# Half key projections moved into wider slots of the first expert loop, and the placing of tokens moved to GpSimd

## What was changed

Slots of the first expert loop take 168 rows in place of 140. In each of its eight slots half a key projection is made (one of the two halves of keys 2 to 5), behind the first product of the slot; its high, rest, middle and low parts are made beside the slot. The loop is unrolled. The loads of key stacks 0 and 1 leave the loop for the place behind it. Keys 6 and 7 are made between the loop and the attention, the last queries in batch 1, and no keys within the attention steps. Queries of the first pair are split and stored in halves. In the attention the two steps without a score are 13 and 17 (they were 4 and 5), the routing comes one or two steps later, score banks rotate over three from batch 3 on (before: from batch 6), and eleven VectorE instructions of the placing go to GpSimd, as twelve. TensorE runs more fillers (`keep_clock`) before and behind the attention steps. GpSimd no longer waits for its last scatter at the end.

```diff
-    CAP = int(1.25 * B * T / NE)
+    CAPS = (int(1.5 * B * T / NE), int(1.25 * B * T / NE))
-    HOPS, HOPS2 = 7, 9
+    HOPS, HOPS2 = 7, 7
-    SPLITS = [("k", 0), ("k", 1), ("q", 0), ("k", 2), ("q", 1), ("k", 3), ("q", 2), ("k", 4), ("k", 5), ("q", 3), ("k", 6), ("k", 7)]
+    SLOT_KEYS = range(2, 6)
+    SPLITS = ([("k", 0), ("k", 1)] + [("j", 2 * b + o) for b in SLOT_KEYS for o in range(2)]
+              + [("h", 0), ("h", 1), ("k", 6), ("q", 1), ("k", 7), ("q", 2), ("q", 3)])
...
-        TWO_BANKS = 6 * NH
+        TWO_BANKS = 3 * NH
+        NO_SCORE = (13, 17)
+        def upcoming(i):
+            if i in NO_SCORE:
+                return None
+            return divmod(AHEAD + i - sum(s < i for s in NO_SCORE), NH)
...
@@ sync @@
             for s in range(2, NE):
...
-                if b < 2:
-                    sp.wait_ge(S[f"k_saved{b}"], 16)
-                    load_key_stack(b, g)
+                if s in (4, 6):
+                    store_keys(s // 2)
...
             overflow(0)
+            for b in range(2):
+                sp.wait_ge(S[f"k_saved{b}"], 16)
+                for g in range(DC):
+                    load_key_stack(b, g)
+            for b in (4, 5):
+                store_keys(b)
...
@@ gpsimd @@
+            def place_hot(b):
+                pool.wait_ge(R[1]["step"], b * HOPS2 + 4)
+                pool.tensor_tensor(hot16[:], hot[:, 0], hot[:, 1], ALU.add).then_inc(R[1]["hot"], 1)
+                pool.tensor_scalar(topf[:], topi[:, 0:2], float(CAPS[1]), None, ALU.mult).then_inc(R[1]["place"], 1)
+            def place_weight(b, u):
+                for c in range(2):
+                    pool.tensor_copy(xrow[c][u][:, D:D + 1], tokid[:, b:b + 1])
+                pool.wait_ge(R[1]["step"], b * HOPS2 + 5)
+                for c in range(2):
+                    pool.tensor_tensor(xrow[c][u][:, D + 1:D + 2], wexp[:, c:c + 1], rb[:, 0:1], ALU.mult)
+            def place_row(b, u):
+                pool.wait_ge(R[1]["step"], b * HOPS2 + 7)
+                pool.wait_ge(R[1]["place"], 4 * b + 1)
+                pool.tensor_tensor(ra[:], topf[:], rs[:], ALU.add)
+                pool.tensor_scalar(keep[:], rs[:], float(CAPS[1]), FAR, ALU.is_ge, ALU.mult).then_inc(R[1]["place"], 1)
+                pool.wait_ge(R[1]["place"], 4 * b + 2)
+                pool.tensor_tensor(ra[:], ra[:], keep[:], ALU.add).then_inc(R[1]["place"], 1)
+                pool.wait_ge(R[1]["place"], 4 * b + 3)
+                pool.wait_ge(R[1]["row2"], b + 1)
+                pool.tensor_copy(pos[u][:], ra[:]).then_inc(R[1]["row"], 1)
...
@@ gpsimd, each batch @@
                 if late:
                     rsqrt(3, b - 1)
+                if late:
+                    place_hot(b - 1)
                 if early:
                     max_parts(b + 1, 0)
                 if late:
+                    place_weight(b - 1, 1 - u)
+                    place_row(b - 1, 1 - u)
                     scatter(b - 1, 1 - u)
+                    place_seen(b - 1)
...
@@ tensor, first expert loop @@
+                    for s in range(NE):
+                        u = s % 2
+                        slot_up(0, s, u, s // 2, s - 1 if s else None)
+                        if s + 1 < NE:
+                            slot_tokens(0, s + 1, 1 - u, (s + 1) // 2)
+                        slot_keys(s)
+                        slot_down(0, s, u, s // 2)
...
@@ tensor, attention steps @@
-                    if b in (1, 2, 4):
-                        n = (4, 5, None, 7)[b - 1]
-                        if i == 0:
-                            keys(n, 0)
-                        if i == 6:
-                            keys(n, 1)
-                    if b == 3:
+                    if b == 1:
                         if i == 0:
                             queries_turn(3)
                         if i == 3:
                             queries(3)
-                        if i == 8:
-                            keys(6, 0)
-                        if i == 13:
-                            keys(6, 1)
...
@@ tensor, behind the attention steps @@
+            keep_clock(2)
+            out_tokens(B - 1, 1)
+            pe.wait_ge(S["h_rinv"], B)
+            keep_clock(1, 5)
+            out_turn(B - 1, 1)
+            keep_clock(2, 5)
+            out_project(B - 1, 1)
+            keep_clock(12, 5)
+            choice_turn(B - 1, 1)
+            keep_clock(2, 5)
+            choice_logits(B - 1, 1)
+            keep_clock(10, 5)
+            choice_ranks(B - 1, 1)
+            keep_clock(34, 5)
```

More of the change, by code:

```diff
@@ L27, in build_program @@
     QUAD = P // HW
-    CAP = int(1.25 * B * T / NE)
-    HC = CAP // 2
+    CAPS = (int(1.5 * B * T / NE), int(1.25 * B * T / NE))
+    HALF = [n // 2 for n in CAPS]
+    WIDE, HIGH = max(CAPS), max(HALF)
     N_OVER = 6
-    STRIDE = 8 * CAP
+    STRIDE = 8 * CAPS[0]
     RW = D + 4
@@ L191, in build_program @@
         S = {n: sem(n) for n in (
-            "passed", "consts_made", "consts_step", "chain", "empty_made", "hide_made",
+            "passed", "consts_made", "consts_step", "chain", "made",
             "wk_in", "wv_in", "w0_in", "wqo_in", "small_in", "len_in", "x_in0", "x_in1", "x_in2", "x_in3",
@@ L233, in build_program, with nth_split, key_bank, query_bank @@
         w2_src = [A[f"L{k}_down"].rearrange("e p c d -> p e c d") for k in range(2)]
[L234 to L246, removed]
-        Q_BANK = (5, 1, 2, 2)
-        TWO_BANKS = 6 * NH
+        slots = [t[0:NE * r].rearrange("(e r) d -> e r d", e=NE)[:, 0:n].rearrange("e (p g) d -> p e (g d)", g=2)
+                 for t, r, n in zip(tok_rows, (STRIDE, CAPS[1]), CAPS)]
+        def nth_split(kind, b):
+            return SPLITS.index((kind, b)) + 1
+        def key_bank(b, o):
+            return bank[6 + o if b in SLOT_KEYS else JOB_BANKS["k", b][o]]
+        PARTS = len(SPLITS)
+        Q_BANK = (5, 1, 2, 2)
+        def query_bank(p, o):
+            if p == 0:
+                return bank[(5, 7)[o]][:, 0:2 * T]
+            return bank[Q_BANK[p]][:, o * 2 * T:(o + 1) * 2 * T]
+        TWO_BANKS = 3 * NH
         def score_bank(n):
@@ L299, in store_queries @@
             def store_queries(p):
-                sp.wait_ge(S["part_l"], nth_split("q", p))
-                sp.dma_start(q_parts[p].rearrange("i c u p t -> p (i c u) t"),
-                             qparts[p % 2].rearrange("p i c (u t) -> p (i c u) t", u=2)).then_inc(S[f"q_saved{p % 2}"], 16)
+                for o in range(DC):
+                    sp.wait_ge(S["part_l"], nth_split("q", p) if p else nth_split("h", o))
+                    saved = S["q_half"] if p == o == 0 else S[f"q_saved{p % 2}"]
+                    sp.dma_start(q_parts[p, o].rearrange("i u p t -> p (i u) t"),
+                                 qparts[p % 2][:, o].rearrange("p i (u t) -> p (i u) t", u=2)).then_inc(saved, 16)
             def load_key_stack(b, g):
@@ L338, in _ @@
                 load_weights(n, "wqo_in")
-            sp.wait_ge(S["empty_made"], 1)
-            blank = empty[:].rearrange("p g d -> p (g d)")
+            sp.wait_ge(S["made"], 2)
+            blank = [empty[0:n].rearrange("p g d -> p (g d)") for n in HALF]
             def empty_slots(k):
                 for e in range(2, NE):
-                    sp.dma_start(slots[k][:, e], blank).then_inc(S[f"emptied{k}"], 16)
+                    sp.dma_start(slots[k][:, e], blank[k]).then_inc(S[f"emptied{k}"], 16)
                 if k:
-                    sp.dma_start(out[B * T:].rearrange("(p g) d -> p g d", g=2), empty[:, :, 0:D]).then_inc(S["emptied1"], 16)
+                    sp.dma_start(out[B * T:].rearrange("(p g) d -> p g d", g=2), empty[0:HALF[1], :, 0:D]).then_inc(S["emptied1"], 16)
             empty_slots(0)
@@ L359, in load_tokens @@
             def load_tokens(k, s, u):
-                sp.dma_start(xtok[u][:].rearrange("p g d -> p (g d)"), at(slots[k], s)).then_inc(F[k][f"x_in{u}"], 16)
+                sp.dma_start(xtok[u][0:HALF[k]].rearrange("p g d -> p (g d)"), at(slots[k], s)).then_inc(F[k][f"x_in{u}"], 16)
             def load_slots(k):
@@ L424, in _ @@
             store_queries(0)
+            sp.wait_ge(S["q_half"], 16)
+            load_query_stack(0, 0)
             sp.wait_ge(S["q_saved0"], 16)
[L426 to L429, removed]
+            load_query_stack(0, 1)
+            for g in range(DC):
+                load_query_stack(1, g)
+            store_keys(6)
             store_queries(1)
@@ L547, in _ @@
             last.then_inc(S["consts_made"], 1)
[L548 removed]
+            pool.wait_ge(S["made"], 2)
             for k in range(2):
                 for u in range(2):
[L552 removed]
+                    pool.dma_start(slots[k][:, u], empty[0:HALF[k]].rearrange("p g d -> p (g d)")).then_inc(R[k][f"put{u}"], 16)
             pool.memset(vals[:, :, :, HD:VW], 1.0).then_inc(S["consts_made"], 1)
@@ L643, in _ @@
                 add_results(s, s % 2)
-                added(s % 2, s // 2)
```

(139 more changed lines are left out.)

235 lines of the change are left out of this document (94 added, 141 removed).

## What the kernel has to compute

```python
x = x + L0_xattn(layernorm(x), ctx, ctx, len, len, W, b)         # one head, masked
x = x + L0_ffn(layernorm(x), switch_w, ..., w1, b1, w2, b2)      # top-1 of 8 experts, no limit of tokens
x = x + L1_xattn(layernorm(x), ctx, Wq, bq, Wk, bk, Wv, bv, Wo, bo)
x = x + L1_ffn(layernorm(x), gate_w, ..., w1, b1, w2, b2)        # top-2 of 8, C = int(1.25 * 896 / 8) = 140

# L1_xattn: 16 heads of 16
q = x @ Wq.T + bq;  k = context @ Wk.T + bk;  v = context @ Wv.T + bv
attn = softmax(einsum('bhtd,bhcd->bhtc', q, k) / sqrt(d), axis=-1)
out = einsum('bhtc,bhcd->bhtd', attn, v) @ Wo.T + bo
# L0_ffn: for each expert e: h = gelu(t @ w1[e] + b1[e]); y = h @ w2[e] + b2[e], kept where routes == e
# L1_ffn: a token ranked beyond C in its expert is dropped
```

## The kernel as it stood

| what | us |
|---|---|
| time, median of 3 | 445.48 |
| profiled execution: its own time, its span | 448.64, 447.0 |
| TensorE, VectorE, ScalarE, GpSimd busy in the span | 398.0, 193.9, 180.5, 124.6 |
| first expert loop starts; its ten slots end | 83.94; 178.47 |
| stretch 101 to 142: TensorE busy, DMA share | 34.94 of 41, 1.02 |
| products of a slot, L851 and L861, TensorE each | 3.81 and 3.83 |
| one batch of keys, L727 x8 | 2.71 |
| stretch 221 to 338 (attention steps): TensorE, VectorE busy | 111.51, 88.19 of 117 |
| stretch 338 to 367: TensorE busy, granted clock | 23.61 of 29, 0.82 |
| stretch 367 to 434 (second expert loop): TensorE busy | 66.36 of 67 |

### One profiled run, no edit

One profiled execution on the slowest core, in us unless ns is written; L12 is line 12 of the kernel. 1 busy time (PEld: TensorE's weight loads), 2 busy tenths in 40 slices (PEclk: granted clock), 3 DMA queues, 4 the chain that ended last, 5 costly groups with the idle time before them and its releaser, 6 DMA issues.

```text
span 447.0 us, 9318 instructions
## 1 busy us (share of the span) xinstructions
PE 398.0 (89%) x3435; PEld 336.3 (75%) x3435; DVE 193.9 (43%) x678; ACT 180.5 (40%) x502; POOL 124.6 (28%) x222
## 2 busy tenths in 40 slices
PE   7999889999878998788999999999998789999980
PEld 3767567899878997663877777678776469999970
DVE  4356355421211111277778685777784311112110
ACT  1433235424331423152565565555565104344230
POOL 3544333013210311232421331313321211423422
PEclk9999699999998999899899999999999699999995
DMA  8999002589999850215995687678600015898711
GB/s 254 371 409 356 22 21 59 137 264 299 302 303 320 283 200 4 87 31 145 349 211 132 157 207 164 161 208 206 154 12 15 13 40 202 269 282 302 213 18 13
DMA packets 35117, 80.41 MB, mean 180 GB/s; under 512 B 11106, under 2 KB 22805, under 8 KB 30338
## 3 DMA queue, kind: packets, MB, share of 16 engines
q1 hardware_dynamic: 30882, 74.50, 54.7%
q0 software_dynamic: 4032, 4.97, 4.6%
q10 hardware_dynamic: 160, 0.37, 0.4%
HBM read 66.06 MB, written 15.04 MB: 181 GB/s over the span
## 4 chain that ended last, share of the span: by engine, by line
PE 68%; DVE 12%; DMA 9%; issue 3%; ACT 2%; POOL 2%; SPq 1%; ACTq 0%; DVEq 0%; POOLq 0%
PE bank L861 14%; PE bank L851 12%; DMA xtok<-slot_tokens 7%; PE bank L710 5%; DVE head_max L1729 5%; PE bank L727 4%; PE bank L991 4%; PE bank L962 4%; PE bank L976 3%; PE bank L979 3%; PE bank L654 2%; PE bank L1009 2%; PE bank L751 2%; DMA slot_tokens<-xpair,pos 2%; PE bank L933 2%
## 5 line engine op out<-in xcount | busy, mean ns | idle before, releaser
L851 PE MATMUL bank<-queries_rest,w 128*128 128x140 f32 x576 | 74.1, 283 | 1.3 <-DVE queries_rest L1533 1.3
L861 PE MATMUL bank<-query_split,w 128*128 128x140 f32 x576 | 74.0, 288 | 0.0
L1729 DVE TENSOR_REDUCE head_max<-bank 112x1 f32<-112x375 f32 x128 | 67.1, 540 | 12.9 <-PE bank L962 12.3
L851 PEld LDWEIGHTS bank<-queries_rest,w 128*128 128x128 f32 x576 | 70.8, 190 | 1.6 <-issue 1.6
L861 PEld LDWEIGHTS bank<-query_split,w 128*128 128x128 f32 x576 | 71.5, 194 | 0.0
L1296 ACT ACTIVATE probsT<-bank 125x336 f32<-125x336 f32 x128 | 56.5, 450 | 36.9 <-PE bank L979 35.5
L1219 ACT ACTIVATE query_split<-bank,small 128x140 f32<-128x140 f32 x144 | 46.5, 373 | 45.0 <-PE bank L851 45.0
L1545 DVE TENSOR_SCALAR xpair<-bank,slot_meta 70x256 f32<-70x256 f32 x36 | 15.7, 475 | 83.6 <-PE bank L869 83.6
L962 PE MATMUL bank<-key_stack,query_stack 128*112 128x375 bf16 x128 | 44.0, 348 | 6.5 <-DVE head_max L1729 5.9
L979 PEld LDWEIGHTS bank<-query_stack,key_stack 128*125 128x125 bf16 x384 | 43.0, 139 | 3.0
L979 PE MATMUL bank<-query_stack,key_stack 128*125 128x112 bf16 x384 | 42.5, 221 | 0.0
(11 more groups left out here) (197 smaller groups left out, 567.8 us busy)
## 6 DMA issues: line engine op xcount, KB each, us to landing
w<-in_L_up SPq DMA_DIRECT2D x18, 1024.0 KB, 6.6
w<-in_L_down SPq DMA_DIRECT2D x18, 1024.0 KB, 6.4
key_stack<-key_parts SPq DMA_DIRECT2D x32, 281.2 KB, 4.9
key_parts<-key_split SPq DMA_DIRECT2D x8, 562.5 KB
ctx<-in_ctx_rows SPq DMA_DIRECT2D x8, 384.0 KB, 10.7
key_stack<-key_parts SPq DMA_DIRECT2D x16, 187.5 KB, 4.9
query_stack<-query_parts SPq DMA_DIRECT2D x32, 84.0 KB, 4.1
xtok<-slot_tokens SPq DMA_DIRECT2D x18, 142.2 KB
```

What stands on the lines that cost most here:

```text
L851: last = mm(bank[1 + q][:, r * CAP:(r + 1) * CAP], w1[u][:, c, f * P:(f + 1) * P], xsT[u][:, c, :], start=(c == 0), stop=(c == 1))
L861: last = mm(bank[5][:, d * CAP:(d + 1) * CAP], w2[u][:, f, d * P:(d + 1) * P], hT[:, f, :], start=(f == 0), stop=(f == FC - 1))
L1729: v.tensor_reduce(hmax[g][:, j:j + 1], bank[score_bank(b * NH + h)][0:T, 0:KL], axis=AX.X, op=ALU.max).then_inc(S["h_max"], 1)
```

## On the chip

The edit saved 2.6% of the run time.

The kernel takes 433.89 us (median of 4 runs, 432.36 to 434.81), the kernel before 445.87 us (4 runs). The ratio is 0.9736, 95% interval 0.9682 to 0.9789: 12.0 us faster. The profiled spans are 432.8 and 447.0 us.

What follows compares the result with a forecast made beforehand. TensorE was taken to bound the first expert loop, with the queue between 101 and 142 us, and was busy 111.5 of 117 us in attention. Sum: 445.5 - 2 - 10.8 - 0.2, 1 us back for coupling: 431.5 us (425 to 440).

Steps and rivals of the forecast that it cites:

- No overflow slot: First expert loop: about 20 overflow rows fit the 28 places added per expert, so no overflow slot is expected.
- A slot of 11.25 us: First expert loop: 7.7 x 1.2 us for two products, about 0.7 for transposes, 1.3 for half a key projection.
- The loop's gain of 2 us: First expert loop: eight slots end at about 175.5 us; gain 3 us, less 1 us for a second skipped branch.
- The second skipped branch: Behind the first expert loop: costs 1 us, while the 3.03 us of issue behind the branches stay.
- the queue's stalls go because the key stacks leave the loop: First expert loop: 2.1 MB in 11.25 us leaves the queue slack once the 3 MB of key stacks load later.
- The keys out of the attention steps, 10.8 us: Attention: without their keys and queries, batches 2 to 4 should take 14.8 us each, 9.0 and 1.8 us less.
- GpSimd's placing: Attention: it frees VectorE of small operations, but VectorE is not the limit, so nothing is counted for it.
- its way to the slow side: Attention: GpSimd delivers maxima 1.5 us or more late in seven batches; with one expert still overflowing, about 449 us.
- batch 1, which was to stay at 17.7: Attention: batch 1 changes its keys for the last queries, so its time was to stay.
- The tail: After the last batch: GpSimd's chain costs some 0.8 us more, fillers keeping the clock above 0.82 give 1 us back.
- for coupling: Whole kernel: 1 us given back in the sum, on the way to 431.5 us.

## Review

### Why the prediction was right, and where it was not

The forecast was 431.5 us (425 to 440); the kernel takes 433.9 us, 12.0 us less than before. The main cause is the width of the slots in the first expert loop. With slots of 168 rows put alone into the old kernel it took 430.6 us beside 444.8, a gain of 14.2 us, and the loop 80.1 us in place of 94.5. Two things make these 14.4 us. The two overflow slots (9.1 us each) are gone while eight slots get 1.5 us longer, which is 6.0 us net. The other 8.4 us are the loop's waits for data, with the lower clock around them (0.96 granted between 101 and 142 us, 1.00 where the waits are gone): with the loads of the key stacks moved out of it, ten old slots ran without them in 86.1 us, and with wide slots they are gone although the stacks stay inside. The rest of the change alone (half key projections in the slots, placing on GpSimd, new steps, new end) took 447.05 beside 445.06 us. The prediction's sum put 10.8 of 14 us on the attention steps, 2 on the loop. What each part would give alone was not asked.

- No overflow slot: right. It was read from the bytes of an overflow slot's scatter, about 20 rows, where each expert got 28 more places. Sixteen scatters in place of twenty show it.
- A slot of 11.25 us from the old one scaled by 168/140 plus half a key projection: right, 11.15 us were measured. The Trainium skill, page "FP8 and Floating Point Precision", section "TensorE Precision Notes", counts four passes through the array for true fp32. That gives, as an estimate, 16 x 4 x 168 / 2.4 GHz = 4.48 us for a product of a slot; the trace has 4.56.
- The loop's gain of 2 us: too small, it was 4.0. The second skipped branch, put at 1 us, cost 0.4 (issue 3.40 against 3.03 us). From its start the loop ran 90.1 us (to 173.2), where the prediction had 91.6 (to 175.5): the slots were 0.1 us shorter each, and 175.5 does not come out of the prediction's own terms, since 83.9 + 8 x 11.25 is 173.9 and the last results add 0.9.
- That the queue's stalls go because the key stacks leave the loop: true of the stacks, but not needed. With the stacks alone moved, ten slots took 86.1 us; with wide slots alone and the stacks inside, eight took 80.1 us, also without a stall.
- The keys out of the attention steps, 10.8 us: 8.3 us. The step that failed here is that GpSimd's placing was counted at nothing because VectorE is not the limit. GpSimd makes the parts of the next batch's maxima behind its sum of a routing row that VectorE gives only at step 14 (it was step 12). TensorE waited 0.92 us for them in each of six batches, and a plain batch took 15.36 us, not 14.8, with the same TensorE work in it (14.37 us busy, 14.38 before). With the two swapped a plain batch took 14.49 us. The prediction had this as its way to the slow side, at 1.5 us a batch. Batch 4 took 16.3 us, with a wait of 0.8 us for a query stack; batch 1, which was to stay at 17.7, took 16.8.
- The tail (GpSimd's chain 0.8 us longer, 1 us back from a higher granted clock), a gain of 0.2 us: the two stages behind the six batches took 34.5 us where they took 34.3. With the fillers the granted clock between the last batch and the second loop was 1.00 where it had been 0.82. But in the profiled execution it was 0.73 around the loop's first product, which took 5.56 us where the kernel before had 4.05.
- The sum: 445.5 - 2 - 10.8 - 0.2 is 432.5. The forecast of 431.5 takes off one more us "for coupling", for which no term is given. What lay between the loop and the attention cost 1.2 us.
- The end was left out of the sum: 2.4 us shorter. With GpSimd's last wait put back it was 1.95 us longer again.

So the mechanism was right in the slots and the keys, but that the total came within 2.4 us is in part luck: 2.0 us too little in the loop and 2.4 at the end that nobody counted stand against 2.5 too much in the attention and 2.2 in the coupling.

Why the rest pays nothing on top of the width: beside wide slots alone it brings 10.2 us to the loop (93.5 against 83.4 us) and 1.4 us around the attention steps, and takes 8.3 us from them and 2.0 from the end. TensorE does the same projections in either place, and once no stall is left in the loop nothing hides them; the 2.0 us are GpSimd's last wait and not the keys'. In the old slots the keys did use the stalls: with them the loop grew by 3.0 us only, for 10.4 us of projections. There the gain was lost behind the loop, with 1.1 MB of stores ahead of the result rows of the expert layer, which the attention needs first. With the 3 MB of key stacks ahead of them too (the whole change with slots of 140) TensorE waited 19.8 us for them, and the kernel took 461.3 us.

Still open: the time ahead of the expert loop, 80.5 to 84.3 us in kernels that differ little there, is as large as the differences between the best kernels. And whether the whole change is slower than its widest part is not settled: the ratios 0.9736 and 0.9695 have intervals that overlap. By stages the rest costs 1.3 us behind the loop's start. Wide slots without the placing on GpSimd, but with the keys in the slots, were not run.

### What to carry to other kernels

When a change has several parts, ask of each what it would give alone: here one constant gave all of it (14.2 us alone, 12.0 with the rest). Work moved to where the bounding engine used to wait is free only as long as it still waits there; a second part of the same change may have taken the wait away. When work goes to an in-order engine, what counts is not its busy share but which of its later steps now stand behind a step that comes late, and the same holds for a queue behind a branch that waits.

### What was not expected of the hardware

Twelve transfers of key stacks took SyncE 7.65 us to issue, 0.64 us each, and a load of 224 KB behind them landed after 10.2 us instead of 2.7; issue time and queue together held TensorE for 14.6 us. In the kernel with the swapped order on GpSimd, a wait of TensorE of 1.9 us for one query stack was followed by 3.7 us at a granted clock of 0.54, near half speed. That batch took 18.10 us, so the wait cost 3.6 us against the neighbouring batches (14.49 us), nearly twice itself. A wait of 0.8 us for the same stack, in the whole change, left the clock at 1.00.
